# Two denominator matmuls in place of four, and the query copy on ScalarE

## The edit

The sum of a unit, 2,048 bf16 columns, is halved once more: VectorE adds its left and right 1,024 columns into a new tile `foldD`, and the denominator takes two matmuls of 512 columns over that tile. `sumD` has one buffer and `foldD` two. The copy of the projected queries from PSUM to `kb` moves from VectorE, where it stood just ahead of the rotation, to ScalarE, ahead of the exponential of step 2 of the unit before the one that uses it. The semaphore `q_cp` counts those copies in place of `r_cp`.

```diff
-    sumD = [at(f"sumD{i}", [128, 4 * B], BF16, 88 + 4 * i) for i in range(2)]
+    sumD = at("sumD", [128, 4 * B], BF16, 88)
+    foldD = [at(f"foldD{i}", [128, 2 * B], BF16, 92 + 2 * i) for i in range(2)]
...
         def den(u):
-            e.wait_ge(r_cp, min(16 + u + 3, 16 + NU))
+            e.wait_ge(q_cp, min(u + 3, NU))
             o = bank(6 + u % 2)
-            e.wait_ge(dadd, 3 * u + 3)
-            for k in range(4):
-                mm = T.matmul(o, ones.ap(), sumD[u % 2][:, k * B:(k + 1) * B], start=k == 0, stop=k == 3)
+            e.wait_ge(dfold, u + 1)
+            for k in range(2):
+                mm = T.matmul(o, ones.ap(), foldD[u % 2][:, k * B:(k + 1) * B], start=k == 0, stop=k == 1)
             mm.then_inc(den_mm, 1)
...
+        def q_copy(u):
+            e.wait_ge(q_mm, u + 1)
+            e.wait_ge(rope, 4 * (16 + u - 3))
+            SC.activation(kb[u % 4].ap(), bank(6 + u % 2), AF.Copy).then_inc(q_cp, 1)
+
+        q_copy(0)
         for u in range(NU):
             for t in range(8):
                 i = 8 * u + t
+                if t == 2 and u + 1 < NU:
+                    q_copy(u + 1)
                 e.wait_ge(st_mm, i + 1)
...
         def rope_q(u):
-            e.wait_ge(q_mm, u + 1)
-            rope_copy(16 + u, bank(6 + u % 2))
             if u >= 4:
                 e.wait_ge(st_mm, 8 * (u - 3))
             rope_mul(16 + u, qr[u % 4].ap(), (u % 2) * B)
...
-            if n == 2 and u >= 2:
+            if n == 2 and u:
+                e.wait_ge(dfold, u)
+            DV.tensor_add(sumD.ap() if n == 2 else accD.ap(), a, b).then_inc(dadd, 1)
+
+        def fold(u):
+            e.wait_ge(dadd, 3 * u + 3)
+            if u >= 2:
                 e.wait_ge(den_mm, u - 1)
-            DV.tensor_add(sumD[u % 2].ap() if n == 2 else accD.ap(), a, b).then_inc(dadd, 1)
+            DV.tensor_add(foldD[u % 2].ap(), sumD[:, 0:2 * B], sumD[:, 2 * B:4 * B]).then_inc(dfold, 1)
...
             if u:
                 add(u - 1, 2, accD.ap(), P[3].ap(), 8 * u)
+                fold(u - 1)
             if u + 1 < NU:
                 rope_q(u + 1)
```

More of the change, by code:

```diff
@@ L123, in build_program @@
     q_mm, st_mm, expd, av_mm = sem("q_mm"), sem("st_mm"), sem("expd"), sem("av_mm")
-    dadd = sem("dadd")
+    dadd, dfold, q_cp = sem("dadd"), sem("dfold"), sem("q_cp")
     den_mm, lnd_s, rden_s, norm = sem("den_mm"), sem("lnd_s"), sem("rden_s"), sem("norm")
@@ L234, in pe @@
                         e.wait_ge(d_wq[(u // 2 + 1) % 3], 16 * ((u // 2 + 1) // 3 + 1))
-                        e.wait_ge(r_cp, 16 + u + 1)
+                        e.wait_ge(q_cp, u + 1)
                         if u >= 2:
@@ L412, in rope_mul @@
             k, w = kb[i % 4], rb[i % 2]
-            e.wait_ge(r_cp, i + 1)
+            if i < 16:
+                e.wait_ge(r_cp, i + 1)
+            else:
+                e.wait_ge(q_cp, i - 15)
             DV.tensor_mul(dst, k.ap(), ct[:, lo:lo + B]).then_inc(rope, 1)
@@ L466, in dve @@
         add(NU - 1, 2, accD.ap(), P[3].ap(), 8 * NU)
+        fold(NU - 1)
         normalise(NU - 1)
@@ L574, in sp @@
             if t == 5:
-                e.wait_ge(dadd, 3 * NU)
+                e.wait_ge(dfold, NU)
             SY.dma_start(out=r[t].ap(), in_=xn[t * 128:(t + 1) * 128, :]).then_inc(d_r[t], 16)
```

## The computation

```python
Q = (x @ W_q).reshape(b, s, 16, 128).transpose(0, 2, 1, 3)
K = (x @ W_k).reshape(b, s, 4, 128).transpose(0, 2, 1, 3)
V = (x @ W_v).reshape(b, s, 4, 128).transpose(0, 2, 1, 3)
Qr = _apply_rope(Q, positions)
...
scores = jnp.einsum('bhqd,bhkd->bhqk', Qr, Kr) / HEAD_DIM ** 0.5
weights = jax.nn.softmax(scores, axis=-1)
out = jnp.einsum('bhqk,bhkd->bhqd', weights, V_rep)
...
x = _layernorm(x + attn(x) @ W_o)
x = _layernorm(x + gelu(x @ W0.T + bias0) @ W1.T + bias1)
```

## Baseline

| what | value |
|---|---|
| time, median of 3 | 1522.95 us (lowest 1522.94) |
| profiled execution, its own time | 1522.66 us |
| span of its slowest core | 1521.1 us (cores 1517.3 to 1521.1) |
| PE busy | 1480.1 us, 97% |
| DVE busy | 585.8 us, 39% |
| ACT busy | 427.4 us, 28% |
| POOL busy | 154.2 us, 10% |
| chain that ended last | PE 92%, DVE 2%, DMA 2% |

### One profiled run, no edit

One profiled execution on the slowest core, in us unless ns is written; L12 is line 12 of the kernel. 1 busy time (PEld: TensorE's weight loads), 2 busy tenths in 40 slices (PEclk: granted clock), 3 DMA queues, 4 the chain that ended last, 5 costly groups with the idle time before them and its releaser, 6 DMA issues.

```text
span 1521.1 us, 18180 instructions; the slowest of 8 cores (1517.3 to 1521.1 us)
## 1 busy us (share of the span) xinstructions
PE 1480.1 (97%) x6912; PEld 670.4 (44%) x6912; DVE 585.8 (39%) x626; ACT 427.4 (28%) x475; POOL 154.2 (10%) x219
## 2 busy tenths in 40 slices
PE   5799999999999999999999999999999999999997
PEld 2344444444444445444444444444444444444443
DVE  0234888888888535203103003013013013022057
ACT  0010888888888305510010110110100100100122
POOL 7000011000000100560100100100100101001000
PEclk9999999999999999999999999999999999999999
DMA  9960443111012960552670760850940930921413
GB/s 137 165 101 0 84 70 57 28 29 26 17 43 61 215 112 1 105 101 45 95 127 1 112 110 0 127 94 1 145 77 0 163 59 12 169 41 28 84 73 149
DMA packets 42388, 116.58 MB, mean 77 GB/s; under 512 B 4032, under 2 KB 16320, under 8 KB 41152
## 3 DMA queue, kind: packets, MB, share of 16 engines
q0 software_dynamic: 38128, 96.48, 39.8%
q1 hardware_dynamic: 4176, 18.94, 3.4%
HBM read 203.49 MB, written 8.39 MB: 139 GB/s over the span
## 4 chain that ended last, share of the span: by engine, by line
PE 92%; DVE 2%; DMA 2%; POOL 1%; issue 1%; ACT 1%; DVEq 0%; ACTq 0%; POOLq 0%
PE ps L319 26%; PE ps L303 25%; PE ps L190 7%; PE ps L255 7%; PE ps L205 7%; PE ps L229 7%; PE ps L290 4%; PE ps L147 3%; PE ps L151 3%; DMA wks<-wk 2%; PE ps L214 2%; DVE r L504 1%; DVE stt L471 1%; PE ps L266 0%; POOL xq L519 0%
## 5 line engine op out<-in xcount | busy, mean ns | idle before, releaser
L319 PE MATMUL ps<-w1s,dg 128*128 128x512 bf16 x2048 | 444.3, 379 | 1.1 <-DVE r L504 0.9
L504 DVE TENSOR_TENSOR r<-r,ps 128x1024 f32<-128x1024 f32 x128 | 156.2, 1220 | 692.8 <-PE ps L319 692.8
L303 PE MATMUL ps<-x1T,w0s 128*128 128x512 bf16 x1792 | 387.9, 379 | 0.0
L319 PEld LDWEIGHTS ps<-w1s,dg 128*128 128x128 bf16 x2048 | 199.9, 98 | 244.2 <-issue 3.9
L336 ACT ACTIVATE P<-ps 128x1024 bf16<-128x1024 f32 x256 | 261.1, 1023 | 66.5 <-PE ps L205 60.0
L303 PEld LDWEIGHTS ps<-x1T,w0s 128*128 128x128 bf16 x1792 | 175.3, 98 | 211.4
L382 ACT ACTIVATE dg<-ps,b0fm 128x1024 bf16<-128x1024 f32 x56 | 62.4, 1114 | 711.6 <-PE ps L303 711.6
L205 PE MATMUL ps<-qr,kv 128*128 128x512 bf16 x512 | 152.1, 379 | 1.7 <-ACT P L336 1.4
L229 PE MATMUL ps<-P,kv 128*128 128x512 bf16 x512 | 152.3, 379 | 0.7 <-ACT P L336 0.7
L190 PE MATMUL ps<-xq,wqs 128*128 128x512 bf16 x512 | 149.8, 379 | 0.0
L205 PEld LDWEIGHTS ps<-qr,kv 128*128 128x128 bf16 x512 | 49.6, 98 | 63.9 <-issue 5.6
(11 more groups left out here) (58 smaller groups left out, 733.4 us busy)
## 6 DMA issues: line engine op xcount, KB each, us to landing
w0s<-w POOLq DMA_DIRECT2D x64, 512.0 KB, 14.2
w1s<-w POOLq DMA_DIRECT2D x64, 512.0 KB, 17.9
wqs<-wq POOLq DMA_DIRECT2D x16, 512.0 KB, 5.6
r<-xn SPq DMA_DIRECT2D x8, 1024.0 KB, 8.6
out<-r SPq DMA_DIRECT2D x16, 512.0 KB, 3.0
xo<-xT POOLq DMA_DIRECT2D x8, 512.0 KB, 57.2
woA<-wo POOLq DMA_DIRECT2D x16, 256.0 KB, 6.4
woB<-wo POOLq DMA_DIRECT2D x8, 512.0 KB, 19.0
```

What stands on the lines that cost most here:

```text
L303: mm = T.matmul(bank(2 * (c % 2) + hq), w0s[c][:, dc, :], x1T[:, dc, hq * B:(hq + 1) * B], start=dc == 0, stop=dc == DC - 1)
L319: mm = T.matmul(bank(4 + 2 * dh + nb), dg[c][:, t * 128:(t + 1) * 128], w1s[c][:, o:o + B], start=c == 0, stop=c == NCK - 1)
L504: DV.tensor_add(half, half, PT[2 + dh].ap()).then_inc(f2_add, 1)
```

## Expected

TensorE was taken to bound attention, busy for all 11.22 us of a unit. Savings of 12.9 and 0.43 us, less 0.7, gave net 12.6: 1522.95 - 12.6 = 1510 us, with 1507 to 1518 in 8 of 10 cases.

## On the chip

Change in run time: -0.87%.

The changed kernel took 1509.6 us (median; 1509.09 to 1510.37) against 1522.95 us (1522.69 to 1522.95): a ratio of 0.9913, 95% interval 0.9900 to 0.9926, so 11 to 15 us less. The forecast was 1510 us.

What follows compares the result with a forecast made beforehand.

Steps and rivals of the forecast that it cites:

- A removed matmul: TensorE in attention: each 512-column matmul is worth 11.22 / 52 = 0.216 us; two fewer save 0.43 us per unit.
- The fold was put at 0.7 to 1.14 us: VectorE, per unit: adding 1,024 bf16 columns, estimated from the 512-column product (425 ns) and the 2,048-column add (2,285 ns).
- VectorE at 9.7 to 10.1 us: VectorE's need in a 10.79 us unit, with a 0.68 us cast removed and the fold added; TensorE stays the limit.
- The upper bound: VectorE's fold: 1.14 us, taken as half the 2,048-column add of 2,285 ns.
- VectorE's wait for the reciprocal: VectorE in attention: 1.3 us per unit (32.8 us over 26) absorbs the fold's own wait.
- the copy at 0.69 us: ScalarE, per unit: priced as its other 128x512 evictions (687 ns), bringing it to 9.83 us of 10.79.
- The feared other side: ScalarE: the copy delays an exponential TensorE needs; 31 units pay 0.69 us, 21 against 13 gained, about 1531; no separate chance.
- 30 units at 0.43 us: Attention units with projection: two denominator matmuls fewer in each save 12.9 us in all.
- 0.7 in the last two units: Last two units, without projection: the copy in one costs 0.7 us, and the denominators save nothing.
- The term for the last denominator: Output projection, where the last denominator runs: two matmuls fewer save 0.43 us.

## Looking back

### Why the prediction was right

**The main cause.** TensorE sets the time of an attention unit, and the change takes two of its 52 matmuls out. Running two extra denominator matmuls in the changed kernel brought the time back to 1523.14 us (before: 1522.83 in that session), and leaving out two in the kernel before, without fold and without moving the copy, gave 1509.65 us, as the change did with 1509.6. The distance between denominators was 11.22 us with four and 10.79 us with two.

**A removed matmul was priced by its step, 0.216 us.** That was right. The profile's row gives 379 ns for one, and 64 of them would be 24 us; the measured gain is 13.4. The records overlap; a unit's length divided by its matmuls is what the path pays. In "TensorE: Matmul & The Clock Gate", section "Wait — 56ns, not 53.3ns?", the Trainium skill gives about 215.7 ns from start to start of 512-column matmuls at 2.4 GHz; the trace agrees, with 0.216 us at a granted clock of 1.00.

**The fold was put at 0.7 to 1.14 us, and VectorE at 9.7 to 10.1 us of a 10.79 us unit.** The fold took 693 ns, the lowest end, and VectorE needs 9.68 us. The upper bound, scaled from the 2,285 ns of the 2,048-column add, was too high: with half as many columns the fold took three tenths of the time. That add writes fp32, while the fold reads and writes bf16 alone; no run changed the type by itself. The Trainium skill says in "VectorE: DVE Perf Modes", "The perf-mode tier table", that an add of two tensors runs at twice the rate in bf16 as in fp32, 1224 ns against 2293 for 2,048 columns in SBUF. The trace agrees in kind: 693 ns for 1,024 bf16 columns against 2,282 for 2,048 of fp32.

**VectorE's wait for the reciprocal, put at 1.3 us a unit, was to absorb the fold's own wait.** It did. In steady units that wait was 1.11 us before (the 1.3 averaged in the last units) and is 0.58 after (14.5 us over 25 units). But it was not spare for everything: with fold and copy both on VectorE the wait is gone, VectorE's cycle is 10.89 us, and the kernel took 1513.06 us. So moving the copy, worth nothing by itself (1522.36 us with it alone), kept the last 3 us or so of the gain.

**ScalarE was to take the copy at 0.69 us and reach 9.83 us.** It took 0.593 us, less than the evictions with a GELU from which it was priced, and ScalarE came to 9.52. The feared other side, an exponential delayed past the moment when TensorE needs it, did not come: the copy takes up waits of 0.27 us, and two exponentials later the rhythm is as before. With the copy alone moved the kernel took 1522.36 us, no more than before.

**The sum was 30 units at 0.43 us, less 0.7 in the last two units, plus 0.43 for the last denominator: 12.6 us.** Two of its terms were wrong, one by 0.4 us too much and one by 0.7 too little, and partly made up for each other; that much of its closeness is luck.

- Only 29 units have both a projection and a denominator, since a unit runs the denominator of the unit before it and the first has none. That gives 12.5 us, not 12.9.
- In the last two units, without projections, the denominators were to save nothing and the copy was to cost 0.7. They lost 0.04 us. From the denominator in the last unit with a projection to the output projection the kernel before took 24.98 us, and the changed one 24.59, where that denominator alone saves 0.43. Two matmuls fewer and nothing else gave 23.95, so the denominators do save there, 0.60 us. The copy alone cost 0.07 us, in one profiled execution of each kernel; it is the fold that costs, 0.58 us between two kernels that differ in it alone. In the changed kernel the last unit's denominator waits 0.48 us for it.

The term for the last denominator was right. So the output projection starts 12.52 us earlier, and behind the last denominator it is 12.96 us earlier. The last feed-forward block still starts 12.95 us earlier. The remaining 0.4 us to the 13.35 us between the medians is well within the interval of the measurement, 11 to 15 us; in the two profiled executions the rest arises inside that block.

### What to carry to other kernels

Where one engine is busy for the whole of a repeating unit, price its instructions by the unit's length over their number, not by the mean duration of a row. Before moving work to another engine, add up that engine's cycle with its own waits and compare it with the unit that you are aiming for, not with the old one: fold and copy together make VectorE's cycle 10.89 us, which fits under 11.22 but not under 10.79. Count what each repetition really runs, the first and the last above all: here one of 30 units had no denominator to save, and in the last two, where TensorE has less work, the fold costs what the matmuls save. A move that changes nothing alone can still be what lets another one pay in full.

### What was not expected

A copy of 128x512 fp32 from PSUM to bf16 took 593 ns on ScalarE and 683 ns on VectorE. And the engines are closer to limiting the unit than busy shares tell: with 9.7 us of work in 10.79 us VectorE seemed a tenth away from the limit. But of the other 1.1 us only the 0.6 us that it waited for the reciprocal, ahead of the scaling, was to spare; its waits for its own results (0.17 us twice) and the small gaps between its instructions took the rest. A cast of 0.68 us was enough to make it the limit.
